# A gated block whose feed-forward runs on tiles sorted by expert, with weights addressed by registers

**Profile.** How to read it: one execution, slowest core, us unless ns; L and a number is a source line. 1 busy time by engine, 2 the same in 40 slices (tenths; PEclk the granted TensorE clock), 3 DMA queues, 4 the chain that set the end, 5 groups by cost and what they waited for, 6 DMA issues and landing times.

```text
span 1712.3 us, 27236 instructions
## 1 busy us (share of the span) xinstructions
PE 1695.6 (99%) x9048; PEld 1447.4 (85%) x9048; DVE 1048.6 (61%) x2145; ACT 826.0 (48%) x2573; POOL 626.0 (37%) x554
## 2 busy tenths in 40 slices
PE   7999999999999999999999999999999999999999
PEld 5888888888888888888888888888888888888887
DVE  5665565556556565556565656565656667787783
ACT  4655555554546454646464645454555555222221
POOL 3534444353535353535353535344444543000000
PEclk9999999999999999999999999999999999999999
DMA  4321212121413131314121312121221223010000
GB/s 135 117 75 58 78 44 91 43 91 38 137 37 98 37 98 37 99 38 136 44 91 37 95 39 87 55 68 56 58 61 53 75 74 105 1 49 28 23 25 25
DMA packets 69982, 112.76 MB, mean 66 GB/s; under 512 B 7456, under 2 KB 24096, under 8 KB 69920
## 3 DMA queue, kind: packets, MB, share of 16 engines
q1 hardware_dynamic: 68912, 111.38, 21.1%
q10 hardware_dynamic: 1008, 0.59, 0.1%
HBM read 105.66 MB, written 6.29 MB: 65 GB/s over the span
## 4 chain that ended last, share of the span: by engine, by line
PE 95%; DVE 3%; ACT 1%; POOL 1%; DMA 0%; issue 0%; SPq 0%
PE ps_kv L1008 10%; PE ps_kv L1010 10%; PE ps_kv L1009 10%; PE ps_y L1008 7%; PE ps_y L1010 7%; PE ps_y L1009 7%; PE ps_s L1067 6%; PE ps_q L1008 6%; PE ps_q L1010 6%; PE ps_q L1009 5%; PE ps_tq L1022 3%; PE ps_tp L1049 3%; PE ps_o L1010 2%; PE ps_o L1009 2%; PE ps_o L1008 2%; PE ps_kv L1036 2%
## 5 line engine op out<-in xcount | busy, mean ns | idle before, releaser
L402 POOL TENSOR_TENSOR w_lo<-raw,w_hi 128x512 fp32r<-128x512 f32 x320 | 404.6, 1291 | 1.9 <-ACT w_hi L452 1.9
L397 POOL TENSOR_TENSOR ssq<-ssq,half 128x4 f32<-128x4 f32 x128 | 128.9, 1007 | 679.8 <-DVE ssq L668 679.8
L489 ACT ACTIVATE work<-ps_s,nmax 128x128 f32<-128x128 f32 x512 | 180.9, 365 | 208.5 <-DVE nmax L706 208.5
L1008 PE MATMUL ps_kv<-w_hi,kvt_hi 128*128 128x512 f32 x640 | 260.0, 406 | 0.1
L1010 PE MATMUL ps_kv<-w_hi,kvt_lo 128*128 128x512 f32 x640 | 251.6, 393 | 0.0
L1009 PE MATMUL ps_kv<-w_lo,kvt_hi 128*128 128x512 f32 x640 | 250.5, 391 | 0.0
L1008 PE MATMUL ps_y<-w_hi,parts 128*128 128x512 f32 x512 | 208.3, 407 | 1.4 <-DVE parts L683 1.4
L1010 PE MATMUL ps_y<-w_hi,parts 128*128 128x512 f32 x512 | 200.6, 392 | 0.0
L1009 PE MATMUL ps_y<-w_lo,parts 128*128 128x512 f32 x512 | 199.8, 390 | 0.0
L481 ACT ACTIVATE work<-ps_kv 128x128 f32<-128x128 f32 x256 | 67.2, 277 | 250.9 <-PE ps_kv L1010 250.7
L452 ACT ACTIVATE w_hi<-raw 128x512 fp32r<-128x512 f32 x320 | 181.1, 634 | 6.1 <-DMA raw<-in_L_xattn_Wq 4.0
(11 more groups left out here) (212 smaller groups left out, 3598.4 us busy)
## 6 DMA issues: line engine op xcount, KB each, us to landing
raw<-in_L_xattn_Wq SPq DMA_DIRECT2D x128, 256.0 KB, 3.1
raw<-in_L_xattn_Wo SPq DMA_DIRECT2D x128, 256.0 KB, 2.8
raw<-in_L_xattn_Wk SPq DMA_DIRECT2D x30, 256.0 KB, 2.8
raw<-in_L_xattn_Wv SPq DMA_DIRECT2D x30, 256.0 KB, 2.9
raw<-in_L_ffn_w SPq DMA_DIRECT2D x24, 256.0 KB, 2.8
out<-y SPq DMA_DIRECT2D x16, 256.0 KB, 2.0
rows<-in_x SPq DMA_DIRECT2D x12, 256.0 KB, 3.0
rows<-in_ctx SPq DMA_DIRECT2D x12, 256.0 KB, 3.9
```

Of the source, the lines that this page charges most:

```text
L397: pow_ = lambda out, a, n: nc.gpsimd.tensor_tensor(out, a, half[:, 0:n], ALU.pow)
L402: nc.gpsimd.tensor_tensor(piece_home(w_lo, it, j), raw_piece(it, j), as_fp32(piece_home(w_hi, it, j)), ALU.subtract).then_inc(w_lo_set, 1)
L489: last = nc.scalar.activation(prob[:, r, :], ps_s[:, r * HD:(r + 1) * HD], ACT.Exp, bias=nmax[:, r:r + 1], accum_out=rsum[:, r:r + 1])
L1008: mm(out, a_hi_, b_hi_, start=k == 0, stop=False)
```

**Timings so far.**

- median of 3 runs: 1714.17 us (1714.16 to 1714.66)
- the profiled execution, its own time: 1714.14 us
- its span in the trace: 1712.3 us
- TensorE matmul busy: 1695.6 us (99%), 9048 instructions
- TensorE weight load busy: 1447.4 us (85%)
- VectorE busy: 1048.6 us (61%)
- ScalarE busy: 826.0 us (48%)
- GpSimd busy: 626.0 us (37%)
- granted TensorE clock: 0.998 of full

**Reference program.**

```python
x = x + tanh(g_xattn) * xattn(layernorm(x), ctx)      # 32 batches x 64 rows x 512
h = layernorm(x)
ratio = mean|h[:, 19:]| / (mean|h[:, :19]| + 1e-8)    # one number per batch
scores = softmax([h, ratio] @ gate_w + gate_b)        # 3 experts
top_val, top_idx = top_k(scores, 2)                   # indices of row 0 of the batch, values per row
top_val /= sum(top_val) + 1e-8
pre = h @ w1[e] + b1[e]                               # 512 -> 512, for e = 0, 1, 2
act = [tanh(pre[0]), gelu(pre[1]), silu(pre[2])]
out_e = act[e] @ w2[e] + b2[e]
x = x + tanh(g_ffn) * sum over i of top_val[i] * out_e[top_idx[i]]
```

**Modification.** The router of the first three quarters' batches runs on chip during the last quarter of the attention (LayerNorm statistics, dots and strengths in iterations 12 to 14; logits, top two, gates and a sort in iteration 15). The batches are sorted by the expert they leave out, and two batches that leave out the same one make a tile of 128 rows: 24 batches in 13 tiles, padded by repeating a batch where a class is odd; the last quarter's 8 batches are routed and sorted later, while the first tiles run, into 5 tiles. A tile runs two experts, each a step. Which expert is read from a table into a register on TensorE and VectorE, and addresses w1, w2, b1 and b2. SyncE reads each batch's number from a table, loads its 64 rows with statistics and gates, and stores them to the output. `up` now keeps the tile's h stationary and moves 512 columns of w1, so the result has rows on partitions: b1 is added by VectorE, ScalarE computes two functions, each with its input scaled by a 0/1 column (the function that isn't chosen gives 0), VectorE adds the two, and TensorE transposes the result ahead of `down`.

```diff
+SETS = ((0, (QUARTERS - 1) * CELLS), ((QUARTERS - 1) * CELLS, CELLS))
+TILES = [n + 1 for _, n in SETS]
+NT = sum(TILES)
+STEPS = 2 * NT
+XBUF = 4
...
+        def kind(n):
+            return (n + n // 2) % 2
+        def expert_of(eng, n):
+            k, t = set_of(n // 2)
+            eng.wait_ge(tab_set, k + 1)
+            at = kind(n) * TILES[k] + t
+            return eng.value_load(pick_t[k][0:1, at:at + 1], min_val=kind(n), max_val=kind(n) + 1)
...
+            def load_tile(t):
+                k, at = set_of(t)
+                half = P // NB
+                for b in range(NB):
+                    r = sp.value_load(slot_t[k][0:1, NB * at + b:NB * at + b + 1], min_val=0, max_val=B - 1)
+                    sp.dma_start(xt[t % XBUF][b * half:(b + 1) * half, :], x2_dram[bass.ds(r * S, S), :]).then_inc(xt_in[t % XBUF], 16)
...
+            def functions(n):
+                t, b = n // 2, n % 2
+                act_e.wait_ge(t_b1, n + 1)
+                wait(act_e, t_turn, n - 1)
+                col = lambda k: xt[t % XBUF][:, k:k + 1]
+                one = (f_one[b], ACT.Gelu, col(ON_A)), (f_two[b], ACT.Tanh, col(OFF_A))
+                two = (f_two[b], ACT.Silu, col(OFF_B)), (f_one[b], ACT.Gelu, col(ON_B))
+                for dst, f, on in (one[::-1], two[::-1], two, one)[n % 4]:
+                    last = nc.scalar.activation(dst, t1[b], f, scale=on)
+                last.then_inc(t_act, 1)
...
-            for T in range(QUARTERS):
-                if T:
-                    router_exp(T)
-                    for f in range(CH):
-                        expert_act(T, 0, f)
-                for e in range(1, NE):
-                    for f in range(CH):
-                        expert_act(T, e, f)
...
+            for n in range(3, STEPS + 1):
+                if n % 2 and (n + 1) // 2 < NT:
+                    h_high((n + 1) // 2)
+                a_high(n - 1)
+                if n < STEPS:
+                    functions(n)
+                if 6 <= n < 6 + CELLS:
+                    if n > 6:
+                        act_e.wait_ge(g_abs, n12 + n - 6)
+                    strength(y_last, junk_a, NIT - 1 - GATED, n - 6, n - 6)
+                if n == 13:
+                    router_exp(1)
...
+            last_unit = {0: (router_logits,), 1: (router_top,), 2: (router_gates,), 3: (row_stats, sort_rank),
+                         4: (sort_slots,), 5: (sort_place, sort_tables)}
...
+                    if q == QUARTERS - 1 and not final:
+                        count = it - GATED
+                        if s == CELLS - 1:
+                            dve.wait_ge(gw_in, it * 16 - GATED * 16 + 16)
+                            dve.wait_ge(y_added, GATED * UNITS)
+                            g_stats_of(g_rows, count)
+                            V.tensor_reduce(gsum[:, :], gw_all.rearrange("p (d e) -> p e d", e=NE), AX.X, ALU.add)
+                        if s == CELLS:
+                            g_shift(count)
+                        if s >= CELLS:
+                            g_dots(g_rows, gw_sb, xn, count, s - CELLS)
+                        if s == UNITS - 1:
+                            g_keep(count)
+                    if final:
+                        for part_of in last_unit.get(s, ()):
+                            part_of(0)
+                        if s == UNITS - 1:
+                            h_rows(0)
...
+            def add_b1(n):
+                chosen[n] = expert_of(dve, n)
+                dve.wait_ge(t_up, n + 1)
+                wait(dve, t_act, n - 1)
+                V.tensor_tensor(t1[n % 2], up_bank[n % 2], b1_sb[:, bass.ds(chosen[n] * D, D)], ALU.add).then_inc(t_b1, 1)
+            def add_functions(n):
+                dve.wait_ge(t_act, n + 1)
+                V.tensor_tensor(f_one[n % 2], f_one[n % 2], f_two[n % 2], ALU.add).then_inc(t_sum, 1)
...
+            later = {3: (late_stats,), 5: (late_shift,), 12: (late_keep, router_sums, router_logits), 14: (router_top,),
+                     15: (router_gates,), 17: (picked, row_stats), 18: (sort_rank,), 19: (sort_slots,), 20: (sort_place,),
+                     21: (sort_tables,)}
+            for c in range(CELLS):
+                later[6 + c] = (late_dots(c),)
+            for n in range(2, STEPS + 2):
+                if n < STEPS:
+                    if n > 2:
+                        add_b1(n)
+                    if n % 2 and (n + 1) // 2 < NT:
+                        h_low((n + 1) // 2)
+                if 2 < n <= STEPS:
+                    a_low(n - 1)
+                if n < STEPS:
+                    if n % 2 == 0 and n // 2 + 1 < NT:
+                        h_rows(n // 2 + 1)
...
+                    add_b2(n)
+                add_expert(n - 2)
+                if n < STEPS:
+                    add_functions(n)
+                for part_of in later.get(n, ()):
+                    part_of(1)
...
-            def up(T, e, f):
-                k = T * (NE * CH) + e * CH + f
-                wait(pe, f_act, k - CH + 1)
-                at = lambda t, c: t[:, w1_cols[e] + c * D + f * P:w1_cols[e] + c * D + (f + 1) * P]
-                split_product(banks[f], [(at(kvt_hi, c), at(kvt_lo, c), hT_hi[:, c, :], hT_lo[:, c, :])
-                                         for c in range(CH)]).then_inc(g1_done, 1)
+            def up(n):
+                chosen[n] = expert_of(pe, n)
+                pe.wait_ge(t_hlo, n // 2 + 1)
+                wait(pe, t_b1, n - 1)
+                hi, lo = hT_hi[n // 2 % 2], hT_lo[n // 2 % 2]
+                split_product(up_bank[n % 2], [
+                    (hi[:, c * P:(c + 1) * P], lo[:, c * P:(c + 1) * P], chosen_cols(kvt_hi, n, c), chosen_cols(kvt_lo, n, c))
+                    for c in range(CH)]).then_inc(t_up, 1)
+            def chosen_cols(t, n, c):
+                return t[:, bass.ds(chosen[n] * ECOLS + c * D, D)]
...
+            def turn_act(n):
+                pe.wait_ge(t_sum, n + 1)
+                wait(pe, t_alo, n - 1)
+                turn_into(turn_bank[n % 2], f_one[n % 2], t_turn)
+            def down(n):
+                pe.wait_ge(t_alo, n + 1)
+                wait(pe, t_y, n - 1)
+                hi, lo = aT_hi[n % 2], aT_lo[n % 2]
+                split_product(down_bank[n % 2], [
+                    (hi[:, f * P:(f + 1) * P], lo[:, f * P:(f + 1) * P], chosen_cols(w_hi, n, f), chosen_cols(w_lo, n, f))
+                    for f in range(CH)]).then_inc(t_down, 1)
...
+            for n in range(3, STEPS + 2):
+                if n < STEPS:
+                    up(n)
+                if n % 2 and (n + 1) // 2 < NT:
+                    turn_h((n + 1) // 2)
+                if n <= STEPS:
+                    turn_act(n - 1)
...
+                down(n - 2)
+                if n == 11:
+                    pe.wait_ge(y_added, N)
+                    strength_sums(1)
+                if n == 16:
+                    picks(1)
```

More of the change, by code:

```diff
@@ L86, in flamingo_block @@
         first_kv = [kT_all[:, j * PIECE:(j + 1) * PIECE] for j in range(CH)]
[L88 to L98, removed]
+        cst = sb("cst", [P, 4 * P + ROWS])
         ident, m_text, m_vis, m_first = (cst[:, i * P:(i + 1) * P] for i in range(4))
+        row_of = lambda name: cst[0:32, 4 * P + ROW_AT[name][0]:4 * P + sum(ROW_AT[name])]
         ssq = sb("ssq", [P, 3, GRP])
@@ new lines, in flamingo_block @@
+        aT_hi, aT_lo = ([t[:, 3 * ECOLS + (2 + k) * D:3 * ECOLS + (3 + k) * D] for k in range(2)] for t in (kvt_hi, kvt_lo))
+        plain = lambda t: t.bitcast(fp32)
+        g_rows = y[:, 0:CELLS, :]
+        y_last = y[:, CELLS:2 * CELLS, :]
+        y_free = g_rows.rearrange("p c d -> p (c d)")
+        b1_sb = rows4[:, 0:NE * D]
+        at_qT = (CELLS * 2 * NB + 2 * NB + GRP) * HD
+        xt = [y_free[:, k * ROW:(k + 1) * ROW] for k in range(3)] + [work[:, at_qT:at_qT + ROW]]
+        hx = [khat_all, sq_all]
@@ L124, in flamingo_block @@
+        t1 = [rows4[:, NE * D:(NE + 1) * D], prob.rearrange("p r k -> p (r k)")]
+        f_one, f_two = ([kT_all[:, (2 * k + j) * D:(2 * k + j + 1) * D] for k in range(2)] for j in range(2))
+        n12 = SETS[0][1]
+        stat = sb("stat", [P, n12, 8])
+        asum = sb("asum", [P, n12])
+        hg = sb("hg", [P, n12, NE])
+        hgt = sb("hgt", [P, CELLS, NE])
+        hgf = sb("hgf", [P, 2, CELLS, NE])
+        gsum = sb("gsum", [P, NE])
+        nmr = sb("nmr", [P, CELLS])
         gwl = sb("gwl", [P, NE])
@@ L125, in flamingo_block, with scratch, take @@
         gb = sb("gb", [P, NE])
[L126 to L129, removed]
+        slot_t = [sb(f"slot_t{k}", [1, 2 * n], i32) for k, n in enumerate(TILES)]
+        pick_t = [sb(f"pick_t{k}", [1, 2 * n], i32) for k, n in enumerate(TILES)]
+        def scratch(region, n):
+            at = [0]
+            def take(*shape):
+                size = 1
+                for k in shape:
+                    size *= k
+                at[0] += size
+                assert at[0] <= region.shape[1], at
```

(197 more changed lines are left out.)

585 lines of the change are left out of this document (274 added, 311 removed).

**Effect.** New time over old: 1.0157, so slower.

| | before | after |
|---|---|---|
| median | 1714.16 us (1713.67 to 1714.66) | 1741.02 us (1740.88 to 1741.40) |
| ratio | | 1.0157, 95% interval 1.0139 to 1.0175 |
| span of the profiled execution | 1712.3 us | 1739.3 us |
| TensorE matmul busy | 1695.6 us (99%) | 1669.4 us (96%) |
| VectorE busy | 1048.6 us | 1070.0 us |

A forecast was written before the change was run, and what follows sets the result against it. The prediction took TensorE alone to bound the feed-forward. It summed -65 us for matmuls, +15 for transposes and +20 for charged stalls to -30 us, forecasting 1684 us, between 1661 and 1716.

The forecast's parts named there:

- TensorE's work in the feed-forward: Feed-forward: 288 fewer matmuls save 65.3 us, 152 more transposes cost 15 us, leaving TensorE 50 us shorter.
- The charge of 15 us for stalls there: Feed-forward: 15 us added because VectorE's in-order queue also gets the second set's dots and two serial sorts.
- forecast of 35 us less: Feed-forward as a whole: TensorE's work 50 us shorter, set against the 15 us charged there.
- The charge of 5 us for the attention: Attention: 5 us added, with ten units taken as overfull by 1 to 2 us in VectorE's in-order queue.
- The strongest rival: TensorE's 36 expert-number reads drain 1 us each, VectorE's stalls double to 40 us: +26 us, 1740 us; slower overall 0.11.

**Why the prediction was wrong.**

**The main cause.** The change put the router's VectorE work of the first 24 batches (three dots with the gate weights a unit, the row statistics, a sum of the gate weights) at the end of each unit's VectorE queue in attention iterations 12 to 14, in series with waits for ScalarE and GpSimd. In each of these iterations that made one loop of the queue, from one row maximum to the next, 19.3 us in place of 14.4 us, and four more 11.0 to 13.1 us in place of 8.5 to 9.0 us, where TensorE's own units last 8.0 to 8.5 us in the kernel before; TensorE idled for it. With the same work moved into VectorE's own waits the kernel took 1702.1 us in place of 1741.0 us; with nearly all of it left out, 1702.7 us.

**TensorE's work in the feed-forward: right.** The forecast was 288 fewer matmuls at 0.227 us, 65 us, against 152 more transposes at 0.1 us, 15 us: 50 us less. The trace shows 0.68 us for three matmuls and 0.11 us a transpose, and TensorE busy for 50.00 of 50 us between 1550 and 1600 us.

**The charge of 15 us for stalls there: too high, and not for the reason given.** From the attention's last addition to the end took 41.8 us less, so 8.2 us of the 50 were lost. The charge was for VectorE's dots and sort of the last quarter's batches. While these ran (1547 to 1643 us) TensorE waited once, for 0.4 us, so the stalls that were forecast did not come. TensorE lost two waits of 1.4 us at other places (1524 and 1727 us), and the time behind its last matmul grew from 3.2 to 6.1 us. That the whole stretch came out within 7 us of the forecast of 35 us less is luck.

**The charge of 5 us for the attention: the step that failed.** The lag behind the kernel before grew by about 46 us in iterations 12 to 14 and 11 us in iteration 15. The prediction named the right mechanism (an in-order queue with overfull units) and mis-sized it: it took ten units as overfull by 1 to 2 us, and fifteen loops were longer by 2.5 to 4.9 us in iterations 12 to 14 alone. It gave no working for the attention; in the feed-forward it had set VectorE's busy time against TensorE's step, as if idle time were free for work that stands elsewhere in the queue. It isn't: in a unit of 11.03 us VectorE idled 1.57 us for exponentials and 1.12 us for a power, and the dots came after both. The Trainium skill's page "PSUM — Partial Sum Buffer" (Engine vs sequencer instructions) says that VectorE's queue is a strict first-in, first-out; the trace agrees, as the row maximum never starts ahead of the dots. The units are also uneven: by the starts of TensorE's score products in the kernel before, the short ones last 8.0 to 8.5 us and the long ones 13.4 to 14.4 us, and the dots were put in the short ones. There was no room in these: before, a loop with one dot took 8.47 us, and one without, an iteration earlier, 8.00 us (1046.42 to 1054.42 us).

The Trainium skill's page "Perfetto Trace Analysis" (Identifying the Most-Contended Engine) calls the engine with the highest occupancy the most contended, and has TensorE's headroom judged by MFU and the weight loads' busy share. By the busy shares that would be TensorE here: between 1120 and 1200 us its weight loads were busy for 59.10 us of 80 and VectorE for 52.64. This case's trace differs, as VectorE set the pace; with the work moved VectorE was busy for 58.83 us and no longer did.

**The router and the sort: small operations in series.** With both left out in iteration 15 alone the kernel took 1729.8 us, 11.3 us less. No run moved them, so that they cost this by their place is argued and not shown.

**The strongest rival: right number, wrong reason.** It put the time at 1740 us through 36 reads of the expert's number that drain TensorE for 1 us each, and VectorE stalls doubled to 40 us. With constants in place of those reads the kernel took 1740.5 us, 0.5 us less: the reads cost nothing that the runs can tell. The stalls pointed the right way and were too small, with 57 us in the attention's iterations alone. The measured 1741.0 us agrees with that sum by accident, and a time that comes out does not prove its terms.

**What stays open.** Between iteration 15 and the attention's last addition, as its last units drain into the feed-forward, the lag grows by about 9 us in every variant. SyncE stores the statistics behind the last weight pieces, and TensorE then idles 3.84 us behind VectorE, which waits for the first tile's rows (SyncE's, VectorE's and TensorE's timelines of the change as made):

```profile
1474.49 1.58 SPq L378 DMA_DIRECT2D raw<-in_L_ffn_w  x2
1476.12 0.44 SPq L476 DMA_DIRECT2D x_scratch<-stat  x1
...
1482.14 4.41 SPq L417 DMA_DIRECT2D y<-x_scratch  x4
```
```profile
1486.11 0.55 DVE L1132 TENSOR_SCALAR work<-y 128x512 f32<-128x512 f32 x1 [2.90 <-DMA y<-x_scratch]
```
```profile
1486.71 0.66 PE L1293 MATMUL ps_kv<-cst,work 128*128 128x128 f32 x4 [3.84 <-DVE work L1132]
```

That is less than half of the 9 us; the rest was not traced. An earlier place for those stores was not tried, nor the moved dots together with a moved sort. With the dots moved the kernel was 12.6 us faster than the kernel before and not 30 us: it was still 28 us behind the kernel before at the attention's last addition, about 11 us of it from iteration 15, 9 us from the drain and the rest from iterations 12 to 14 and the part before.

**What to carry to other kernels.**

Whether an engine has room for more work is read from its loop, from one recurring operation to the next with the waits in it, against the loop of the bounding engine in the same units; a mean busy share hides both the waits and uneven units. Work that nobody waits for goes right behind the operation that starts another engine's answer, not at the end of the unit: 39 us hung on the place alone, with no work removed. Each term of a rival sum needs its own test, even where the total comes out.

**What the runs showed of the hardware.**

- Addresses formed from a register cost TensorE no time that the runs can tell: a table read of 306 ns and 151 ns of register work a step ran on its sequencer while earlier matmuls ran, 36 times, and with constants in their place the kernel took 1740.5 us against 1741.0 us.
- The granted clock fell where TensorE idled repeatedly: 0.94 of full from 1120 to 1200 us, where it was busy for 70.10 of 80 us (before, and with the work moved: 1.00). A clock below 1.00 in a window is part of that window at the lower of the two levels, 1.2 GHz. With 0.94 there, 0.98 from 1220 to 1300 us and 0.95 from 1320 to 1420 us, at most some 11 us of full-speed work was lost to it (an estimate: what each clock lacks of 1, times its stretch). How much of that the kernel's time felt was not separated, but VectorE's wait for exponentials in the slow loops stayed at 1.57 us, as before.
- A dot of 0.85 us took 1.81 us while GpSimd subtracted weights, and GpSimd's three subtractions took 4.48 us in place of 3.79 us a unit earlier; a dot that began ahead of it, within the same three, took 0.85 us. In turn, with a dot beside it GpSimd's power took 1.62 to 1.66 us in place of 1.01 us, where the dots had been moved into the wait for it. GpSimd's timeline of the change as made:

```profile
1138.51 3.79 POOL L519 TENSOR_TENSOR w_lo<-raw,w_hi 128x512 fp32r<-128x512 f32 x3
...
1150.96 4.48 POOL L519 TENSOR_TENSOR w_lo<-raw,w_hi 128x512 fp32r<-128x512 f32 x3
```
